# The last mixture's gated products go round four PSUM banks instead of two

### What is the reference?

```python
def _L3_ffn_ref(hidden_states, router_w, expert_bias, w_gate, w_down, w_gate_shared, w_down_shared):
    ...
    combine = jnp.zeros((T, NUM_EXPERTS), dtype=x.dtype)
    combine = combine.at[jnp.arange(T)[:, None], top_idx].set(top_w)
    h1 = jax.nn.silu(jnp.einsum('th,eih->eti', x, w_gate))
    h1w = h1 * combine.T[:, :, None]
    routed = jnp.einsum('eti,ehi->th', h1w, w_down)
    shared = jax.nn.silu(x @ w_gate_shared.T) @ w_down_shared.T
    return (routed + shared).reshape(B, S, H)
```

### Which lines change?

The product of a chunk past the lead goes to bank 4 + 2 (j % 2) + p, so each bank is written every fourth half-chunk instead of every second. The lead's products stay in 6 + p. The wait of the product for the low part that last read its bank goes from n - 2 (`_hl` at n - 1) to n - 4 (`_hl` at n - 3). Readers of the product follow to the new bank. No matmul, activation, product or transfer is added or removed.

```diff
+        def hidden_bank(j, p, lead):
+
+            return 6 + p if j < lead else 4 + 2 * (j % 2) + p
...
-            def m3_high(n, p):
+            def m3_high(n, p, at):
                 if not isinstance(n, int) or n >= 2:
                     waits(act, "m3")("_down", n - 1)
-                hidden_high(act, "m3", n, p, P, 6 + p)
+                hidden_high(act, "m3", n, p, P, at)
...
-                        m3_high(n, p)
+                        m3_high(n, p, hidden_bank(j, p, lead))
...
             def m3_hidden(i, j, p, lead):
                 n = 2 * (CHUNKS * i + j) + p
-                if not isinstance(n, int) or n >= 2:
+                if j < lead and n >= 2:
                     waits(dve, "m3")("_hl", n - 1)
+                elif not isinstance(n, int) or n >= 4:
+                    waits(dve, "m3")("_hl", n - 3)
                 waits(dve, "m3")("_silu", n + 1)
...
-                    V.tensor_tensor(bank(6 + p), bank(2 + p), half(t_c[:, slot], p), ALU.mult).then_inc(R("m3", "_hid"), 1)
+                    V.tensor_tensor(bank(hidden_bank(j, p, lead)), bank(2 + p), half(t_c[:, slot], p), ALU.mult).then_inc(R("m3", "_hid"), 1)
...
                     m3_hidden(i, j, 1, lead)
-                    hidden_low(dve, "m3", n, 0, P, 6)
+                    hidden_low(dve, "m3", n, 0, P, hidden_bank(j, 0, lead))
...
-                    hidden_low(dve, "m3", n + 1, 1, P, 7)
+                    hidden_low(dve, "m3", n + 1, 1, P, hidden_bank(j, 1, lead))
```

### What does the profiler show before the change?

One profiled execution on the slowest core, in us unless ns is written; L12 is line 12 of the kernel. 1 busy time (PEld: TensorE's weight loads), 2 busy tenths in 40 slices (PEclk: granted clock), 3 DMA queues, 4 the chain that ended last, 5 costly groups with the idle time before them and its releaser, 6 DMA issues.

```text
span 989.0 us, 15417 instructions
## 1 busy us (share of the span) xinstructions
PE 908.0 (92%) x5251; PEld 572.4 (58%) x5271; DVE 672.0 (68%) x1114; ACT 557.2 (56%) x969; POOL 181.8 (18%) x155
## 2 busy tenths in 40 slices
PE   9989998999899878989899967999899999999997
PEld 5566645665545533436545635776246777777775
DVE  4566627777779568568658853532547988888896
ACT  5356624556545444466456531332476888888886
POOL 0111022332000000000020006332301333334430
PEclk9999999999999998999999999999999999999999
DMA  9000000101000000000000052302107978888872
GB/s 352 1 1 0 0 8 25 45 19 62 1 2 1 2 0 1 0 1 2 1 1 2 2 236 65 103 23 62 43 1 178 231 224 222 223 227 227 227 213 71
DMA packets 27747, 76.77 MB, mean 78 GB/s; under 512 B 4464, under 2 KB 10864, under 8 KB 27264
## 3 DMA queue, kind: packets, MB, share of 16 engines
q1 hardware_dynamic: 26448, 73.50, 25.7%
q0 software_dynamic: 1248, 2.57, 0.8%
HBM read 72.31 MB, written 5.27 MB: 78 GB/s over the span
## 4 chain that ended last, share of the span: by engine, by line
PE 67%; DVE 16%; ACT 9%; issue 6%; DMA 2%; SPq 0%; POOL 0%; DVEq 0%; another core or an unknown queue 0%; ACTq 0%; POOLq 0%
PE ps L698 10%; PE ps L700 9%; PE ps L699 9%; PE ps L547 4%; PE ps L539 3%; PE ps L1053 3%; PE ps L564 2%; PE ps L558 2%; PE ps L1069 2%; PE ps L211 2%; ACT arena L1705 2%; PE ps L1353 2%; ACT rstd L229 2%; ACT rstd L232 1%; DVE arena L671 1%
## 5 line engine op out<-in xcount | busy, mean ns | idle before, releaser
L698 PE MATMUL ps<-parts 128*128 128x512 f32 x416 | 177.8, 427 | 7.1 <-DVE parts L912 3.4
L700 PE MATMUL ps<-parts 128*128 128x512 f32 x416 | 163.4, 393 | 0.0
L699 PE MATMUL ps<-parts 128*128 128x512 f32 x416 | 163.2, 392 | 0.0
L728 ACT ACTIVATE parts<-ps 128x512 fp32r<-128x512 f32 x192 | 114.9, 598 | 62.7 <-PE ps L700 33.6
L732 DVE TENSOR_TENSOR parts<-ps,parts 128x512 fp32r<-128x512 f32 x192 | 131.1, 683 | 1.0 <-ACT parts L728 0.9
L2252 DVE TENSOR_TENSOR ps<-ps,arena 128x512 f32<-128x512 f32 x156 | 109.2, 700 | 24.6 <-DVE parts L732 13.5
L698 PEld LDWEIGHTS ps<-parts 128*128 128x128 f32 x416 | 77.9, 187 | 63.4 <-DVE ps L2252 31.2
L1851 ACT ACTIVATE ps<-ps 128x512 f32<-128x512 f32 x156 | 90.8, 582 | 13.6 <-PE ps L700 2.8
L716 POOL TENSOR_TENSOR parts<-ring,zeros 128x1024 fp32r<-128x1024 f32 (+2 forms) x36 | 50.9, 1422 | 241.8 <-PE ps L700 189.4
L700 PEld LDWEIGHTS ps<-parts 128*128 128x128 f32 x416 | 78.1, 188 | 17.9
L252 PE MATMUL ps<-zeros 128*128 128x512 bf16 x289 | 74.8, 411 | 10.2 <-issue 6.1
(11 more groups left out here) (422 smaller groups left out, 1417.9 us busy)
## 6 DMA issues: line engine op xcount, KB each, us to landing
arena<-m_comb SPq DMA_DIRECT2D x156, 256.0 KB, 4.1
ring<-m_in SPq DMA_DIRECT2D x20, 512.0 KB, 5.5
arena<-m_in SPq DMA_DIRECT2D x4, 1408.0 KB
pack<-pack_in SPq DMA_DIRECT2D x1, 2058.5 KB, 10.6
ring<-m_up_in SPq DMA_DIRECT2D x8, 256.0 KB, 2.6
slots_x<-empty_in SPq DMA_DIRECT2D x1, 1491.6 KB, 6.7
pack<-pack_in SPq DMA_DIRECT2D x1, 1185.0 KB, 14.8
pack<-pack_in SPq DMA_DIRECT2D x1, 1149.5 KB, 12.5
```

Of the source, the lines that this page charges most:

```text
L698: nc.tensor.matmul(dst, w_high, x_high, start=start, stop=False, skip_group_check=True)
L699: nc.tensor.matmul(dst, w_high, x_low, start=False, stop=False, skip_group_check=True)
L700: return nc.tensor.matmul(dst, w_low, x_high, start=False, stop=stop, skip_group_check=True)
L728: nc.scalar.activation(m_hh[0:rows, p], ps[0:rows, src, :], ACT.Copy).then_inc(R(t, "_hh"), 1)
```

### How fast was the old version?

| what | before |
|---|---|
| time, median of 3 executions (lowest to highest) | 988.45 us (987.16 to 988.88) |
| the profiled execution: its time, its span | 990.82 us, 989.0 us |
| mean granted TensorE clock | 0.980 |
| busy in 840 to 900 us, in the last mixture: PE, VectorE, ScalarE, GpSimd | 60.00, 53.02, 48.69, 21.50 us |
| matmuls started in these 60 us, granted clock | 249, 1.00 |
| DMA share and rate in these 60 us | 0.81, 223 GB/s |
| The product (L2252): one, number | 700 ns, 156 |
| the low part (L732): one, number over all mixtures | 683 ns, 192 |

### What did the forecast say?

TensorE was taken to bound the stage, with a short stall caused by VectorE: 78 chunks times 0.13 us is 10.1 us, and 988.45 - 10.1 = 978.3 us. Forecast 978.8 us, between 975.5 and 984.0 us.

### Did it help?

Faster: a run takes 0.77% less time than it did.

| what | before | after |
|---|---|---|
| time, median (lowest to highest) | 988.45 us (987.16 to 991.66, 7 executions) | 981.86 us (976.29 to 986.54, 7 executions) |
| ratio to before | | 0.9923, 95% interval 0.9901 to 0.9946 |
| profiled execution: first `gate` of the last mixture starts at | 741.1 us | 741.4 us |
| from that start to the end of the span | 989.0 - 741.1 = 247.9 us | 980.5 - 741.4 = 239.1 us |
| matmuls that run in 780 to 840, 840 to 900, 900 to 960 us | 249, 249, 249 | 265, 258, 260 |

The kernel is 0.8% faster.

The account below looks back on a forecast made before the run.

Parts of the forecast that it names:

- The cause: Last mixture, VectorE: the product waits for the end of the low part just ahead; four banks make that one long done.
- TensorE with a short stall: TensorE bounds the stage: 2.76 us for twelve matmuls of a 2.89 us chunk, the rest one stretched first `gate` matmul.
- 2.5: VectorE's chain after the change: two low parts and two products at 0.60 us each, about 2.5 us against TensorE's 2.76.
- 0.28 us: How much earlier a product can start on VectorE: steps of 0.88 against 0.60 us; only 0.14 us needed.
- a stall of 0.13 us in each of 78 chunks: TensorE's `gate` stall, taken off every chunk past the lead: 10.1 us saved in all.
- a way to a slower kernel: Delayed low parts stall each `down` by 0.1 us more than saved, or transfers hold products: about 992 us; slower, chance 0.04.
- somewhat less: A gain somewhat below 10.1 us was likelier than more, since low parts may be issued later and hold `down`.
- the feared delay of `down`: VectorE's new order issues low parts later, so each `down` of a chunk stalls 0.1 us more than the gate stall saved.

### Why was the prediction right?

**The cause was named, and it is the whole of the gain.** In the last mixture VectorE alternates between two instructions, the product (an expert's hidden values times the routing weight, into a PSUM bank) and the low part (which reads that bank). The prediction said that the product started late because it waited for the end of the low part just ahead of it on VectorE, and that this stalled the first matmul of a `gate`, whose bank the product frees. Four banks with the old wait kept took 989.67 us (ratio to before 1.0021, 0.9997 to 1.0045), with VectorE idle for the low part by 12.4 us and the matmuls' weight loads waiting 27.3 us for the product, as before the change. With the wait relaxed as well the kernel took 981.86 us, ratio 0.9923 (0.9901 to 0.9946); the first of these waits was gone and the second was 4.8 us. The Trainium skill, Perfetto Trace Analysis, section Optimization Strategy, says that a gap that repeats on the engine which should be saturated can mean too little SBUF or PSUM. Here the wait of 27.3 us in sum stayed with two more PSUM banks alone, and fell to 4.8 us with the relaxed wait that they make possible.

**What set the pace was VectorE, not TensorE with a short stall.** The prediction took TensorE as the bound of the stage, with one short stall a chunk. In the kernel before each low part started 0.60 or 0.61 us after the product, and the next product 0.80 to 0.92 us after the low part: four instructions, 0.60 + 0.88 + 0.60 + 0.81 = 2.89 us, just the length of that chunk, with no wait for another engine. Twelve matmuls need 2.72 us. So VectorE's chain with its own waits was the longer one, and TensorE followed it. Without these waits VectorE needs about 4 x 0.60 = 2.4 us (the prediction wrote 2.5), TensorE's 2.72 us are the longer, and what a chunk can gain is the difference of the two engines, not how much earlier the product may start.

**How much earlier a product can start** was read as 0.28 us, the difference between a step of 0.88 us from low part to product and one of 0.60 us from product to low part. The trace after has that step at exactly 0.60 us. So here an instruction of VectorE starts 0.09 us before the end of the one ahead of it, unless it must wait for that one's end, and then 0.80 to 0.92 us pass from start to start. The 0.28 us was the size of one such step; others are 0.20 and 0.31 us. The Trainium skill, VectorE: DVE Perf Modes, section The DRAIN you can't avoid, says of eight copies in a chain that a semaphore after each costs nothing extra. That isn't so for this pair: both kernels signal after each instruction, and the wait for the one just ahead cost 0.20 to 0.32 us, so the measurement decides.

**The size of the gain was two errors that partly cancel.** The prediction counted a stall of 0.13 us in each of 78 chunks, 10.1 us, since it read an undisturbed matmul as 0.23 us from a chain printed to two places. With nothing in its way a chunk takes 2.72 us, 0.227 us a matmul, and in 780 to 960 us before it took 2.91 us on the mean, 0.19 us more (less in the first chunks of the mixture). That some other matmuls before (0.24 and 0.25 us) were held too fits this. The gain that the wait was hiding is 12.1 us: the change without its weight loads needs 235.8 us from the first `gate` to the end, where before it was 247.9 us, and leaving out the loads in the kernel before leaves that at 247.9 us.

**Part of it was given back to the transfers.** With the loads the change needs 239.1 us: 3.3 of the 12.1 us are lost again in these traces. TensorE at full pace asks for 640 KB every 2.72 us, which is 241 GB/s; in 780 to 900 us the transfers carry 234 to 239 GB/s at a share of 1.02 or 1.03, and VectorE waits 6.4 us for routing weights in 780 to 950 us. The prediction named the transfers, which were 0.81 to 0.84 busy at 223 to 226 GB/s before, only as a way to a slower kernel. Scaled by 2.89 / 2.72 the share would have been 0.86 to 0.89; it went above 1. The step that fell short is thus the size of the gain, 10.1 us for what is 12.1 less 3.3 = 8.8 us, and the allowance for "somewhat less" was given for the wrong reason: the feared delay of `down` by later low parts isn't there, as without the loads no such wait is left.

**The medians say less than the traces, and the closeness of the forecast is partly luck.** Between the medians lie 988.45 - 981.86 = 6.6 us, 3.1 us less than the forecast of 978.8 us had. The executions of the changed kernel happened to have TensorE at the clock's lower level for longer (44 us on the mean, by the mean clock of each, against 37 in 38 executions of the kernel before), and the last section shows how that lengthens the layers ahead. An estimate that moves the span of every execution to 36 us at the lower level, at 0.36 us a microsecond as found there, gives 986.5 us before, 975.9 with the change (give or take 0.5) and 974.0 without the loads (0.5): a gain of 10.6 us, and about 2 us more without the loads. By the same estimate the profiled execution of the changed kernel, from which the 3.3 us come, was slower than most, so 2 to 3 us is what is known of this loss. That 10.1 us comes so near 10.6 is the sum of a stall taken too small and a loss left out.

**Rate or burst.** With each weight load cut into four and half of it moved a chunk later the length was 238.7 us at 234 GB/s, so the burst ahead of one chunk's routing weights doesn't seem to be the cause, though the smaller transfers could hide a small gain. That leaves the mean rate, but not as a fixed ceiling: with 192 KB added to each load the kernel took 987.9 us, in executions from 978.64 to 994.41 us, where a rate of 234 to 239 GB/s would have given 992 us at least. What sets the rate in an execution stays open.

**The feared delay.** The way to a slower kernel, 992 us by low parts that hold `down`, didn't come: without the loads no wait of TensorE or its weight loads is listed in 780 to 950 us, and the matmuls follow each other every 0.227 us.

### What carries over to other kernels?

Where two instructions that follow each other on VectorE share a buffer, the wait that guards it is one for the end of the instruction just ahead, and here that cost 0.20 to 0.32 us each time. Give the buffer so many copies that the wait is for an instruction long done, and look for this in the trace as a start-to-start step that is longer one way than the other. Add up the start-to-start steps of the engine that seems to have time to spare: if they make the whole of a loop step, it sets the pace, though the other engine is the one shown as busy throughout. Before counting on the gain, work out what rate the transfers would need at the new pace: a DMA share of 0.81 to 0.84 before was enough for them to become the next limit once a chunk was 6% shorter. Read the floor of a chunk from a stretch without any stall, not from the commonest rounded step.

### What did the runs show of the hardware?

**The clock doesn't fall at the same places in every execution, and this goes with most of the scatter.** The page's row of the granted clock, of the change, in 40 slices:

```profile
PEclk9999999999899998999999998899999999999999
```

and of four banks with the old wait:

```profile
PEclk9999999999999999999999998999999999999999
```

The layers ahead of the mixture have the same instructions in both. By the granted clock of stretches of 20 us, taken as a mix of its two levels, TensorE was at 1.2 GHz there for 44.4 us in the first and for 30.7 us in the second, and the mixture began at 741.4 and at 736.1 us. Over all eight profiled executions of this study, 30.7 us at the lower level went with a begin at 735.6 to 736.3 us, 37.5 us with 740.7 to 741.1, and 44.4 us with 741.4 to 742.4. That is up to 6.8 us, as large as the gain of the change, and why the length of the stage tells kernels apart that a median of four to ten times hardly does. In the mixture itself the clock was 1.00 in all of them. The 38 executions of the kernel before that were taken beside the other runs have their span and mean clock on record: the time at the lower level in them goes with the span at 0.36 us a microsecond, and explains enough of it that the scatter falls from 2.3 to 1.0 us (standard deviations).

**The DMA share isn't proportional to the bytes.** Before, 223 to 226 GB/s showed as 0.81 to 0.84; after, 234 to 239 GB/s as 1.02 to 1.03, but 228 as 0.96; with more bytes in the loads, 236 and 242 as 0.96; without the loads, 192 GB/s as 0.70 to 0.72. The median from issue to landing of 256 KB of routing weights went from 4.1 to 6.3 us with only 5% more bytes a second, which would fit transfers that now queue behind each other.
